# Sixteen multiplies on ScalarE and two wide sums on VectorE, instead of four multiplies and twelve narrow sums, in a mixture-of-experts combine

## Chip, cores and metric

One core of one Trainium2 chip. Times are device microseconds of one launch. Engines are called PE (TensorE), DVE (VectorE), ACT (ScalarE), POOL (GpSimd) and SP (SyncE, which only issues transfers here).

## What is computed

The input is x of 16 x 256 tokens with 128 channels, in float32. Two residual blocks follow one another: a gated linear recurrence, and a mixture of 32 experts of which each token uses four.

```python
x = x + layernorm(recurrence(layernorm(x)))        # gates by two 128x128 matrices, then a scan over time
# second block, xn = layernorm(x)
scores = sigmoid(xn @ gate_w.T)
_, ids = top_k(scores + e_bias, 4)
w = take(scores, ids); w = w / sum(w)              # four weights per token
y[e] = (silu(xn @ w1[e]) * (xn @ w3[e])) @ w2[e]   # for the chosen experts
out = x + layernorm(sum over k of w[k] * y[ids[k]])
```

## The kernel before

The 4096 tokens are 32 tiles of 128 (one token per partition). Four tiles make a group (`GT = 4`), so there are `G = 8` groups, and four groups make a half (`HALVES = 2`).

**First stage.** PE, ACT and DVE run the recurrence and the gating, group by group. As soon as a group's target rows are known, POOL scatters its normalised tokens to DRAM, sorted by expert: 16 indirect transfers a group, one for each tile and choice (L310).

**Expert stage.** For each half, SP loads blocks of 128 sorted rows, PE multiplies them by the experts' matrices, ACT and DVE do the activation, and the results go back to DRAM, to `ys[h]`.

**Gathers.** When a half's results are stored, POOL gathers them back: for each group, choice `k` and tile `j`, one indirect transfer of 128 rows into `yk[h][:, j, k, :]` (L321), 16 for a group and 128 in all, in this order. Gathers of groups 0 to 6 count on one semaphore for each group (`s_yk[g]`), and those of the last group on one for each choice (`s_last[k]`). The first half's gathers run while the second half's experts are still being computed.

**Combine.** After the expert stage of both halves ACT and DVE work through the groups. For each group, ACT (`first_choice`, L497) waits for the gathers and writes `mix = yk[k=0] * weight`, four instructions of 128x128, one for each tile. DVE (`combine`, L909) then adds the other three choices, `mix = yk[k] * weight + mix`, 12 instructions of 128x128. The tile `mix` has three buffers, `mix`, `xn` and `hn`, taken in turn, and by these names the profile shows them. DVE takes statistics (L520, L525), ACT the square root (L513), and DVE the reciprocal and the shift (`inverse` L886, `shift_last` L890). ACT normalises in place (`norm_last`, L504), DVE adds the result to `x_sb` (`add_last`, L895), and SP stores the group. Reciprocal, shift, normalisation and add of a group are done in the middle of the next group's combine: DVE's order in `combine(g)` is sums, `inverse(g-1)`, sums, `shift_last(g-1)`, sums, statistics of g, `add_last(g-1)`, aggregate of g. ACT's order is `first_choice(g)`, `norm_last(g-1)`, square root of g. The last group's sums wait, choice by choice, for its gathers.

Each engine runs its instructions in program order; order and waits are written by hand.

Of the kernel before, what the change touches and what calls it, by code (L numbers as in the profile page):

```python
# [5 lines left out]
ALU = mybir.AluOpType  # L6
ACT = mybir.ActivationFunctionType
# [8 lines left out]
K = 4  # L16
GT = 4
# [6 lines left out]
def sandwich_kernel(nc: bass.Bass, x, Wi, bi, Wr, br, cap, gate_w, w1, w3, w2, e_bias, out, xs, ys):  # L24
# [3 lines left out]
    G = TILES // GT  # L28
    GH = G // HALVES
    TH = TILES // HALVES  # L30
# [11 lines left out]
    with ExitStack() as ctx:  # L42
        def sb(name, shape, dt=F32):
            return ctx.enter_context(nc.sbuf_tensor(name, shape, dt))

        def sem(name):
            return ctx.enter_context(nc.semaphore(name))
# [31 lines left out]
        th_all, wt_all = sb("th_all", [P, TILES, E]), sb("wt_all", [P, TILES, K])  # L79
# [36 lines left out]
        yk = [sb(f"yk{h}", [P, TH, K, C]) for h in range(HALVES)]  # L116
        mix = [sb("mix", [P, GT, C]), xn, hn]
# [35 lines left out]
        s_yk, s_last = [sem(f"s_yk{g}") for g in range(G - 1)], [sem(f"s_last{k}") for k in range(K)]  # L153
        l_mix, a_first, c_ve, c_std, c_rstd, c_shift, a_last, c_fin = (sem(n) for n in (
            "l_mix", "a_first", "c_ve", "c_std", "c_rstd", "c_shift", "a_last", "c_fin"))
# [171 lines left out]
        def _(act):  # L327
# [157 lines left out]
            def first_choice(g):  # L485

                h, b = int(g >= GH), g % 3
                act.wait_ge(v_wt, g + 1)
                if g >= 3:
                    act.wait_ge(c_fin, g - 2)  # L490
                if g == G - 1:
                    act.wait_ge(s_last[0], 16 * GT)
                else:
                    act.wait_ge(s_yk[g], 16 * GT * K)
                for j in range(GT):
                    t = g * GT + j
                    ins = act.activation(mix[b][:, j, :], yk[h][:, t - h * TH, 0, :], ACT.Identity, scale=wt_all[:, t, 0:1])  # L497
                ins.then_inc(a_first, 1)
# [9 lines left out]
            for g in range(G):  # L508
                first_choice(g)
                if g:  # L510
                    norm_last(g - 1)
                act.wait_ge(c_ve, g + 1)
                act.activation(std3[:, g % 2, :], mv3[:, g % 2, :, 1], ACT.Sqrt, bias=eps_c[:]).then_inc(c_std, 1)  # L513
# [3 lines left out]
        def _(dve):  # L517
            def bn(source, st):
                for j in range(GT):
                    ins = dve.bn_stats(st[:, j, :], source(j))  # L520
                return ins

            def aggregate(st, mv):
                for j in range(GT):
                    ins = dve.bn_aggr(mv[:, j, :], st[:, j, :])  # L525
                return ins
# [238 lines left out]
            def weigh(g, part):  # L765
# [23 lines left out]
                if part == 6:  # L789
# [12 lines left out]
                                     op0=ALU.max, op1=ALU.add).then_inc(v_ebias, 1)  # L802
# [81 lines left out]
            def inverse(g):  # L884
                dve.wait_ge(c_std, g + 1)
                dve.reciprocal(rstd3[:, g % 2, :], std3[:, g % 2, :]).then_inc(c_rstd, 1)  # L886

            def shift_last(g):
                dve.wait_ge(c_rstd, g + 1)
                dve.scalar_tensor_tensor(out=shift3[:, g % 2, :], in0=mv3[:, g % 2, :, 0], scalar=-1.0,  # L890
                                         in1=rstd3[:, g % 2, :], op0=ALU.mult, op1=ALU.mult).then_inc(c_shift, 1)

            def add_last(g):
                dve.wait_ge(a_last, g + 1)
                dve.tensor_tensor(x_sb[:, g * GT:(g + 1) * GT, :], mix[g % 3][:], x_sb[:, g * GT:(g + 1) * GT, :],  # L895
                                  ALU.add).then_inc(c_fin, 1)

            def combine(g, h):

                b = g % 3  # L900
                dve.wait_ge(a_first, g + 1)
                for k in range(1, K):
                    if g == G - 1:
                        dve.wait_ge(s_last[k], 16 * GT)
                    if k > 1:
                        dve.wait_ge(l_mix, g * K + k - 1)
                    for j in range(GT):
                        t = g * GT + j
                        ins = dve.scalar_tensor_tensor(out=mix[b][:, j, :], in0=yk[h][:, t - h * TH, k, :],  # L909
                                                       scalar=wt_all[:, t, k:k + 1], in1=mix[b][:, j, :],  # L910
                                                       op0=ALU.mult, op1=ALU.add)
                    ins.then_inc(l_mix, 1)
                    if k == 1 and g:
                        inverse(g - 1)
                    if k == 2 and g:
                        shift_last(g - 1)
                dve.wait_ge(l_mix, g * K + K - 1)
                bn(lambda j: mix[b][:, j, :], st3).then_inc(l_mix, 1)
                if g:
                    add_last(g - 1)  # L920
                dve.wait_ge(l_mix, g * K + K)
                aggregate(st3, mv3[:, g % 2, :, :]).then_inc(c_ve, 1)

            for g in range(G):
                combine(g, int(g >= GH))
# [226 lines left out]
```

## Time and profile before

| | |
|---|---|
| time, median of 3 runs | 383.83 us (382.83 to 384.34) |
| profiled execution | 384.0 us, its span 382.1 us |
| busy share of the span | PE 53%, DVE 57%, ACT 53%, POOL 66% |
| chain of waits by engine | POOL 45%, issue 18%, PE 17%, ACT 6%, DVE 5%, DMA 4% |

The span is the time from the first to the last instruction of the profiled execution; its time is 1.9 us longer. The busy shares are means over stages with different limits. An indirect transfer counts as busy on POOL while POOL prepares it; its data land later.

### The profile page before, as it was taken

To read this page: it belongs to the slowest core of one execution; us is meant where nothing else is said; L and a number is where in the kernel's file an instruction comes from. 1 tells how busy PE (TensorE), PEld (TensorE's weight loads), DVE (VectorE), ACT (ScalarE), POOL (GpSimd) and SP (SyncE) were. 2 spreads that over 40 slices of the span, in tenths; PEclk is the share of its full clock that TensorE was granted. 3 is DMA by queue.
4 is the path that set the end of the run, shared out by engine and by line. 5 is a ranking of instruction groups with operands and counts; after the bars stand their busy time and mean duration, and the time that the engine had idled before them with its cause. 6 is when DMAs were issued, how large, how long until landed. Compare 5 with 4: busy or idle time off the path is not lost.

```text
span 382.1 us, 5985 instructions
## 1 busy us (share of the span) xinstructions
PE 204.2 (53%) x1229; PEld 170.6 (45%) x1230; DVE 218.7 (57%) x945; ACT 201.2 (53%) x493; POOL 253.4 (66%) x292
## 2 busy tenths in 40 slices
PE   1564463574474489999995699999940000000000
PEld 0133152353253379999885599999840000000000
DVE  3265668778768638688544167864458644050524
ACT  6857568877975555566552255666543432120412
POOL 3000774777777777777776777777777777777760
PEclk9965656655665559999999599999995555555555
DMA  4999998111111156777764477888751332131311
GB/s 128 317 292 286 274 342 207 50 48 56 48 53 53 48 150 175 205 227 209 220 182 144 121 189 209 224 218 226 194 140 48 106 80 76 55 82 49 82 52 58
DMA packets 86074, 56.59 MB, mean 148 GB/s; under 512 B 8960, under 2 KB 81952, under 8 KB 86048
## 3 DMA queue, kind: packets, MB, share of 16 engines
q1 hardware_dynamic: 56096, 29.01, 27.2%
q0 software_dynamic: 8192, 16.79, 15.8%
q10 hardware_dynamic: 21760, 10.49, 9.5%
q8 instruction: 10, 0.16, 0.2%
q14 instruction: 16, 0.13, 0.1%
HBM read 25.86 MB, written 30.41 MB: 147 GB/s over the span
## 4 chain that ended last, share of the span: by engine, by line
POOL 45%; issue 18%; PE 17%; ACT 6%; DVE 5%; DMA 4%; SPq 3%; POOLq 1%; ACTq 0%; DVEq 0%
POOL xs_dram L310 29%; POOL yk L321 17%; PE bank L1084 5%; PE bank L1103 4%; SPq L235 2%; PE bank L1093 2%; PE bank L1079 2%; ACT xn L331 1%; DMA xb<-xs_dram 1%; DVE st L520 1%; ACT L344 1%; PE bank L973 1%; DMA x_sb<-in_L_attn_x_dram 1%; PE bank L980 1%; ACT hn L331 1%
## 5 line engine op out<-in xcount | busy, mean ns | idle before, releaser
L310 POOL DMA_INDIRECT xs_dram<-xn_all,row_xs x128 | 126.9, 991 | 77.0 <-DVE row_xs L569 38.6
L321 POOL DMA_INDIRECT yk<-ys_dram,row_ys x128 | 123.0, 961 | 40.4 <-issue 38.4
L1084 PE MATMUL bank<-w,xbT 128*128 x320 | 69.2, 341 | 0.0
L823 DVE TENSOR_TENSOR act_a<-silu,bank 128x192 f32<-128x192 f32 x80 | 28.3, 354 | 49.8 <-ACT silu L464 47.9
L1084 PEld LDWEIGHTS bank<-w,xbT 128*128 128x128 f32 x320 | 53.1, 200 | 0.3 <-issue 0.2
L1103 PE MATMUL bank<-w2s,aT 96*128 x320 | 50.2, 279 | 0.1
L461 ACT COPY xbT<-bank 128x256 f32<-128x256 f32 x80 | 29.8, 373 | 37.2 <-PE bank L1079 35.3
L1103 PEld LDWEIGHTS bank<-w2s,aT 96*128 96x128 f32 x320 | 42.0, 191 | 1.8 <-issue 1.5
L464 ACT ACTIVATE silu<-bank 128x192 f32<-128x192 f32 x80 | 26.5, 331 | 26.0 <-PE bank L1084 25.3
L1079 PE MATMUL bank<-ident,xb 128*128 128x128 f32 x160 | 33.7, 290 | 9.0 <-DMA xb<-xs_dram 7.0
L830 DVE COPY yb<-bank 128x256 f32<-128x256 f32 x80 | 33.9, 423 | 5.9 <-PE bank L1103 4.9
L1093 PE MATMUL bank<-ident,act_a 128*96 128x128 f32 x160 | 31.4, 278 | 1.6 <-issue 1.3
L468 ACT COPY aT<-bank 96x256 f32<-96x256 f32 x80 | 28.9, 361 | 3.3 <-PE bank L1093 2.5
L973 PE MATMUL bank<-ident,xn 128*128 128x128 f32 x32 | 8.5, 416 | 37.0 <-ACT xn L331 37.0
L1079 PEld LDWEIGHTS bank<-ident,xb 128*128 128x128 f32 x160 | 21.4, 150 | 11.3 <-DMA xb<-xs_dram 8.6
L973 PEld LDWEIGHTS bank<-ident,xn 128*128 128x128 f32 x32 | 5.4, 207 | 42.9 <-ACT xn L331 42.9
L1093 PEld LDWEIGHTS bank<-ident,act_a 128*96 128x96 f32 x160 | 19.9, 129 | 6.5 <-issue 2.8
L909 DVE SCALAR_TENSOR_TENSOR mix<-yk,wt_all,mix 128x128 f32<-128x128 f32 x36 | 10.3, 348 | 18.3 <-ACT mix L497 18.2
L909 DVE SCALAR_TENSOR_TENSOR xn<-yk,wt_all,xn 128x128 f32<-128x128 f32 x36 | 10.2, 346 | 17.2 <-DMA yk<-ys_dram,row_ys 10.9
L994 PEld LDWEIGHTS bank<-gateT,xn2T 128*128 128x128 f32 x64 | 13.8, 307 | 8.7 <-ACT xn2T L391 6.1
L520 DVE BATCH_NORM_STATS2 st<-x_sb 128x6 f32<-128x128 f32 x64 | 13.9, 280 | 4.9 <-DMA x_sb<-in_L_attn_x_dram 4.6
L967 PE MATMUL bank<-xnT,wrT 128*128 128x512 f32 x16 | 15.8, 1089 | 1.0 <-ACT xnT L386 1.0
(161 smaller groups left out, 363.7 us busy)
## 6 DMA issues: line engine op xcount, KB each, us to landing
xb<-xs_dram SPq DMA_DIRECT2D x160, 64.0 KB
ys_dram<-yb ACTq DMA_DIRECT2D x80, 128.0 KB, 2.9
xs_dram<-zeros SPq DMA_DIRECT2D x2, 2048.0 KB, 13.4
ys_dram<-zeros SPq DMA_DIRECT2D x2, 2048.0 KB, 12.0
x_sb<-in_L_attn_x_dram SPq DMA_DIRECT2D x8, 256.0 KB, 5.6
xs_dram<-xn_all,row_xs POOLq DMA_INDIRECT x128, 2.3
yk<-ys_dram,row_ys POOLq DMA_INDIRECT x128, 2.5
out_dram<-x_sb SPq DMA_DIRECT2D x8, 256.0 KB, 2.3
```

Source lines behind the costliest of these rows:

```text
L310: pool.indirect_dma_start(out=xs[h], out_offset=bass.IndirectOffsetOnAxis(ap=row_xs[:, j, k:k + 1], axis=0), in_=xn2_all[:, j, :], in_offs ...
L321: pool.indirect_dma_start(out=yk[h][:, j - h * TH, k, :], out_offset=None, in_=ys[h], in_offset=bass.IndirectOffsetOnAxis(ap=row_ys[:, j, ...
L461: act.copy(xbT[:, p, :, :].rearrange("c b t -> c (b t)"), ps_xbT[p][:, 0:2 * P]).then_inc(b_xc[h], 1)
L464: act.activation(silu[:, o, :, :], ps_gu[o][:, 0:4 * I].rearrange("t (b w i) -> t b w i", b=2, w=2)[:, :, 0, :], ACT.Silu).then_inc(b_silu ...
L468: act.copy(aT[:, p, :, :].rearrange("i b t -> i (b t)"), ps_aT[p][0:I, 0:2 * P]).then_inc(b_aTc[h], 1)
L823: dve.tensor_tensor(act_a[:, o, :, :], silu[:, o, :, :], ps_gu[o][:, 0:4 * I].rearrange("t (b w i) -> t b w i", b=2, w=2)[:, :, 1, :], ALU ...
L830: dve.tensor_copy(yb[:, (i + 1) % BODY, :, :].rearrange("t b c -> t (b c)"), ps_y[o][:, 0:2 * P]).then_inc(b_yc[h], 1)
L909: ins = dve.scalar_tensor_tensor(out=mix[b][:, j, :], in0=yk[h][:, t - h * TH, k, :], scalar=wt_all[:, t, k:k + 1], in1=mix[b][:, j, :], o ...
L1079: ins = pe.transpose(ps_xbT[p][:, b * P:(b + 1) * P], xb[:, 2 * i + b, :], ident[:])
L1084: ins = pe.matmul(ps_gu[o][:, b * 2 * I:(b + 1) * 2 * I], xbT[:, o, b, :], w13[:, bass.ds(expert(i - 1, b), 1), :, :].rearrange("c a w i - ...
L1093: ins = pe.transpose(ps_aT[p][0:I, b * P:(b + 1) * P], act_a[:, p, b, :], ident[:])
L1103: ins = pe.matmul(ps_y[o][:, b * P:(b + 1) * P], aT[:, o, b, :], w2s[:, bass.ds(expert(i - 3, b), 1), :].rearrange("i a c -> i (a c)"), st ...
```

## The change

In all groups but the last, ACT multiplies all sixteen gathered 128x128 pieces by their weights, in place in `yk`, and no longer writes `mix`. DVE then makes two sums over the four tiles of the group at once: choices 0 and 1 plus choices 2 and 3 (two inputs of 128x1024, in place), and the first half of that plus the second (128x512, into `mix`). Both are scalar_tensor_tensor with the constant 1.0 as scalar. The reciprocal and the shift of the group before stand together between the two sums. ACT's wait for the add of three groups earlier stays in the last group only. The last group's own work is as before.

```diff
                 act.wait_ge(v_wt, g + 1)
-                if g >= 3:
+                if g == G - 1:
                     act.wait_ge(c_fin, g - 2)
-                if g == G - 1:
                     act.wait_ge(s_last[0], 16 * GT)
                 else:
                     act.wait_ge(s_yk[g], 16 * GT * K)
+                    for t in range(g * GT, g * GT + GT):
+                        for k in range(K):
+                            row = yk[h][:, t - h * TH, k, :]
+                            ins = act.activation(row, row, ACT.Identity, scale=wt_all[:, t, k:k + 1])
+                    ins.then_inc(a_first, 1)
+                    return
                 for j in range(GT):
...
                 dve.wait_ge(a_first, g + 1)
-                for k in range(1, K):
-                    if g == G - 1:
-                        dve.wait_ge(s_last[k], 16 * GT)
+                if g < G - 1:
+                    rows = yk[h][:, g * GT - h * TH:(g + 1) * GT - h * TH, :, :]
+                    dve.scalar_tensor_tensor(out=rows[:, :, 0:2, :], in0=rows[:, :, 0:2, :], scalar=1.0, in1=rows[:, :, 2:4, :],
+                                             op0=ALU.mult, op1=ALU.add).then_inc(l_mix, K - 2)
+                    if g:
+                        inverse(g - 1)
+                        shift_last(g - 1)
+                    dve.wait_ge(l_mix, g * K + K - 2)
+                    dve.scalar_tensor_tensor(out=mix[b][:], in0=rows[:, :, 0, :], scalar=1.0, in1=rows[:, :, 1, :],
+                                             op0=ALU.mult, op1=ALU.add).then_inc(l_mix, 1)
+                for k in range(1, K if g == G - 1 else 1):
+                    dve.wait_ge(s_last[k], 16 * GT)
                     if k > 1:
                         dve.wait_ge(l_mix, g * K + k - 1)
```

## Rows read from the trace of the kernel before

**Rows 1.** The page's chain that ended last, shares of the span by line.

```profile
POOL xs_dram L310 29%; POOL yk L321 17%; PE bank L1084 5%; PE bank L1103 4%; SPq L235 2%; PE bank L1093 2%; PE bank L1079 2%; ACT xn L331 1%; DMA xb<-xs_dram 1%; DVE st L520 1%; ACT L344 1%; PE bank L973 1%; DMA x_sb<-in_L_attn_x_dram 1%; PE bank L980 1%; ACT hn L331 1%
```

**Rows 2.** Timeline: first and last gather, and DVE behind (start, us, operation, idle before).

```profile
209.94 0.97 POOL L321 DMA_INDIRECT yk<-ys_dram,row_ys  x1 [1.69 <-DMA ys_dram<-yb]
...
370.75 0.94 POOL L321 DMA_INDIRECT yk<-ys_dram,row_ys  x1 [0.30 <-issue]
373.29 1.14 DVE L909 SCALAR_TENSOR_TENSOR xn<-yk,wt_all,xn 128x128 f32<-128x128 f32 x4 [3.85 <-DMA yk<-ys_dram,row_ys]
...
376.58 0.18 DVE L886 RECIPROCAL rstd<-std 128x4 f32<-128x4 f32 x1 [0.36 <-ACT std L513]
...
378.67 0.69 DVE L895 TENSOR_TENSOR x_sb<-xn,x_sb 128x512 f32<-128x512 f32 x1 [1.71 <-ACT xn L504]
```

**Rows 3.** Stages of L321: stretch, its us, POOL busy (count), granted clock, DMA share.

```profile
284.40:371.70 87.30, 66.49 (x69) 0.51 0.26 71
```

**Rows 4.** Timeline: POOL transfers beside two-input operations of DVE.

```profile
302.11 0.67 DVE L895 TENSOR_TENSOR x_sb<-xn,x_sb 128x512 f32<-128x512 f32 x1
302.20 1.39 POOL L321 DMA_INDIRECT yk<-ys_dram,row_ys  x1 [0.30 <-issue]
...
159.94 0.68 DVE L750 SCALAR_TENSOR_TENSOR ys_shift<-val_all,unpack_all 128x512 f32<-128x512 f32 x1
160.25 1.20 POOL L310 DMA_INDIRECT xs_dram<-xn_all,row_xs  x1 [0.30 <-issue]
...
179.93 0.68 DVE L770 TENSOR_TENSOR hot<-val_all,top_rows 128x512 f16<-128x512 f32 x1
179.97 1.47 POOL L310 DMA_INDIRECT xs_dram<-xn_all,row_xs  x1 [0.30 <-issue]
```

**Rows 5.** Timeline of the first group's combine and the next one's multiplies.

```profile
283.31 1.28 ACT L497 ACTIVATE mix<-yk,wt_all 128x128 f32<-128x128 f32 x4 [2.17 <-DVE yb L830]
284.62 3.49 DVE L909 SCALAR_TENSOR_TENSOR mix<-yk,wt_all,mix 128x128 f32<-128x128 f32 x12 [1.96 <-ACT mix L497]
...
288.22 0.94 POOL L321 DMA_INDIRECT yk<-ys_dram,row_ys  x1 [0.30 <-issue]
...
289.67 1.26 ACT L497 ACTIVATE xn<-yk,wt_all 128x128 f32<-128x128 f32 x4
```

**Rows 6.** Groups by line and shape: busy us, mean ns, idle time before.

```profile
L535 DVE SCALAR_TENSOR_TENSOR biased<-th_all,ebias_half 128x128 f32<-128x128 f32 x8 | 2.3, 292 | 13.6 <-ACT th_all L348 13.6
L630 DVE SCALAR_TENSOR_TENSOR gated<-ti,xnT 128x512 f32<-128x512 f32 x8 | 5.3, 666 | 5.1 <-ACT ti L363 5.1
L331 ACT ACTIVATE xn<-x_sb,shift,rstd 128x128 f32<-128x128 f32 x32 | 13.1, 480 | 0.5 <-DVE shift L530 0.5
L504 ACT ACTIVATE mix<-mix,shift,rstd 128x128 f32<-128x128 f32 x12 | 4.9, 482 | 13.0 <-DVE shift L890 13.0
L497 ACT ACTIVATE mix<-yk,wt_all 128x128 f32<-128x128 f32 x12 | 3.8, 388 | 15.3 <-DMA yk<-ys_dram,row_ys 13.1 <-DVE yb L830 2.2
```

**Rows 7.** Timeline of a later group (2): sums, the reciprocal, the next group's multiplies.

```profile
297.79 1.14 DVE L909 SCALAR_TENSOR_TENSOR hn<-yk,wt_all,hn 128x128 f32<-128x128 f32 x4 [1.53 <-ACT hn L497]
...
298.84 0.17 DVE L886 RECIPROCAL rstd<-std 128x4 f32<-128x4 f32 x1
...
303.31 1.26 ACT L497 ACTIVATE mix<-yk,wt_all 128x128 f32<-128x128 f32 x4
```

**Rows 8.** Timeline of groups 5 and 6: multiplies, and a gather 4.9 us later.

```profile
333.32 1.28 ACT L497 ACTIVATE hn<-yk,wt_all 128x128 f32<-128x128 f32 x4 [13.04 <-DMA yk<-ys_dram,row_ys]
...
338.26 0.94 POOL L321 DMA_INDIRECT yk<-ys_dram,row_ys  x1 [0.30 <-issue]
...
353.34 1.28 ACT L497 ACTIVATE mix<-yk,wt_all 128x128 f32<-128x128 f32 x4 [13.10 <-DMA yk<-ys_dram,row_ys]
...
358.23 0.94 POOL L321 DMA_INDIRECT yk<-ys_dram,row_ys  x1 [0.30 <-issue]
```

## The prediction

> **What bounds the kernel now.** I read the chain of waits first. Its largest shares belong to GpSimd's two lines of indirect transfers, and in the last quarter of the span it is L321 alone, gather behind gather [rows 1]. The timeline of GpSimd shows why: the 128 gathers start at 209.94 us and the last starts at 370.75 us, 0.30 us after the end of the one before it, whatever the other engines do [rows 2]. An undisturbed gather lasts 0.944 us, so one starts every 1.248 us. After the last start come 382.1 - 370.75 = 11.35 us: its landing, the last group's sums, its normalisation and add [rows 2]. So from 209.94 us the end moves only if a gather takes longer or if the 11.35 us change. ACT and DVE, which the change rearranges, finish each of groups 0 to 6 long before GpSimd is done.
>
> The reader should therefore ask one thing of this change: does anything in it touch the gathers? The grouped row of the stretch from 284.4 us shows that something touches them already: 69 gathers are busy for 66.49 us, and 69 x 0.944 would be 65.14, so 1.35 us are lost [rows 3]. Lined up with DVE, the long gathers tell by what. The gather at 302.20 us takes 1.39 us. DVE's add of two SBUF tiles (L895) runs from 302.11 to 302.78, and the gather ends 0.81 us after it. The scatter at 160.25 takes 1.20 us; a scalar_tensor_tensor of two SBUF tiles (L750) runs from 159.94 to 160.62, and the scatter ends 0.83 us after it [rows 4]. A normal gather's 0.944 less 0.82 says that it comes to a point 0.125 us after its start at which it waits for a running DVE operation with two SBUF inputs. I call this its wait point. The scatter at 179.97, whose wait point lies only 0.165 us after the DVE operation's recorded start, was held by 0.5 us [rows 4]. So a hold begins at most 0.165 us after the DVE start and lasts to the DVE end.
>
> In the Trainium skill, "SBUF — State Buffer", section "Who interferes with whom", says that a two-input DVE instruction contends with GpSimd work that reads SBUF, but reports tensor_tensor as not stalling a DMA that GpSimd issues, since writing descriptors needs the other interface. The 1.39 us gather disagrees with the second half; by it the sum below would be about nothing, and that is the second rival.
>
> **The change part by part.** *ACT.* Four multiplies of a group become sixteen. Four take 1.26 us, or 1.28 after an idle wait [rows 5]. One takes 0.388 in the mean [rows 6], so the next follows every (1.26 - 0.388) / 3 = 0.291 us, and sixteen take 1.26 + 12 x 0.291 = 4.75 us (4.77 after a wait). No row has in-place multiplies with a scale alone. Normalisations in place take 482 ns and those into another tile 480 [rows 6], so in place is costed at nothing; the upper bound is that heavier form's whole 0.48 us for each, or 7.7 us. I take the multiply's own pace.
>
> *DVE.* Twelve sums of 128x128, 3.49 us in one piece [rows 5], become two. A scalar_tensor_tensor with a constant scalar takes 0.292 us at 128 columns and 0.666 at 512 [rows 6]. The line through both gives 1.17 us for 1024 columns; twice the 512 form, 1.33, is the upper bound. I take 1.17 and, for the second sum, 0.67. DVE loses 3.49 - 1.84 = 1.65 us a group, which is worth nothing at the end: DVE is idle there.
>
> *The wait.* DVE now starts on a group 4.75 + 0.03 us after ACT does, where it was 1.31 us [rows 5]. Behind it on DVE stand the reciprocal, the shift, the statistics and the add of the group before; ACT's next group waits for the variance. Reciprocal to add takes 378.67 - 376.58 = 2.09 us, and the reciprocal begins 0.09 us before the sum in front of it ends [rows 2, 7]. So the add (0.67 us) runs from E + 2.00 to E + 2.67, with E the end of the wide sum. From the add's end to ACT's next multiply took 303.31 - 302.78 = 0.53 us [rows 4, 7], so that starts at E + 3.20, and a group's cycle is 4.78 + 1.17 + 3.20 = 9.15 us, against (303.31 - 289.67) / 2 = 6.82 before [rows 5, 7]. From 283.31 us five cycles end near 329, before group 5's gathers have landed (333.32 in the old run [rows 8]), so groups 5 and 6 again wait for their gathers and the longer cycle is hidden behind GpSimd. The last group's first multiply comes 9.15 us after group 6's data, near 365 us by the sum below, and ends by 367. DVE's first sum there waits for the gathers of the second rows, the last of which is the eighth from the end: it starts at 370.75 - 8 x 1.248 = 360.8 and lands 373.29 - 370.75 = 2.54 us later [rows 2], at 367.3 with the same delay; the last lands at 377.3. So the 11.35 us tail stays. If that cover were gone, each us would cost one.
>
> *The dropped wait* on the add of three groups earlier costs and gives nothing: DVE itself now writes the tile, behind that add.
>
> *The gathers.* The wide sum is nearly as long as the 1.248 us between wait points, so most of them catch one. Group by group:
> - Group 0: multiplies from 283.31 to 288.08, sum 288.11 to 289.28. The gather of 288.22 has its wait point at 288.345: held 0.94 us [rows 5]. Its successor starts at 290.40.
> - Group 1: the second sum ends at 289.98; from the end of the sums to the next multiply took 289.67 - 288.11 = 1.56 us [rows 5], so multiplies run from 291.54 to 296.29 and the sum from 296.32 to 297.49. The fifth gather after 290.40 waits at 296.765: held 0.73. After a held gather the next wait points are E + 1.245 and E + 2.493. The second sum, some E + 0.25 to E + 0.92, catches neither; the add catches the second: 0.18.
> - Groups 2 to 4: after the add's hold, wait points fall at E + 3.915 and every 1.248 us on, the fifth at E + 8.907. The next sum ends at E + 9.15: held 0.24. With the add's 0.18 this repeats: 3 x 0.42 = 1.26.
> - Groups 5 and 6 start when their own last gather lands, so their phase to GpSimd is fixed. Now the wait points fall 338.385 - 333.32 = 5.065 and 358.355 - 353.34 = 5.015 us after the first multiply [rows 8]; the sum runs from 4.80 to 5.97. Held 0.91 and 0.96, and 0.18 for each add.
>
> Together 0.94 + 0.91 + 1.26 + 1.09 + 1.14 = 5.34 us. The old stretch lost 1.35, which goes with the old phases. The gathers end 4.0 us later, and with them the kernel: 384.0 + 4.0 = 388.0 us against the profiled execution. The median of the three runs is 0.17 below it, so I forecast **387.8 us**. All holds scale with the wide sum: at 1.33 us the total is 1.1 more. The four middle groups have the least sure phase; each wide sum there holds between 0 and about 1.1 us (its whole length less a short onset), which for the four is 1.4 us less or 3 more than I count.
>
> **The rivals.**
> *The phase slips (ends not slower).* In groups 0, 5 and 6 the wait point lies only 0.235, 0.265 and 0.215 us after the sum's start. A hold sets in at most 0.165 us after the start, so if sixteen multiplies take 0.05 to 0.27 us longer than 4.77 (a pace of 0.295 to 0.31 us instead of 0.291), the gather passes before the hold begins, and the next wait point comes when the sum is over. That takes away 0.94 + 0.91 + 0.96 = 2.8 us and leaves 1.2: 385.0 us, within 0.5% of before. For it speaks that the pace rests on runs of four; against it, that these runs agree to 0.02 us and that the middle groups shift too, mostly towards longer holds.
> *The wide sums don't hold the gathers*, because what holds is only the plain add, or some other trait. Then the narrow sums' share of the 1.35 us goes, at most 1.35 - 0.45, the hold of the add at 302.11 alone, and nothing takes its place: 382.9 to 383.8 us, say 383.5. Against it stands the L750 row.
> *ACT becomes the bound.* Its last group's multiply would have to start after 377.3 - 3.7 = 373.6 us (itself and two runs of sums, 1.26 + 2 x 1.2 us, ahead of the last landing). With seven cycles from 283.31 us that is a cycle of 12.9, so multiplies of 8.5 us a group or 0.53 each. At 0.6 each the cycle is 14.0 and the end 7.7 us later than forecast, 395.5. Even the upper bound of 0.48 stays below.
> *Faster.* All of the holds that could go are worth 1.35 us, 0.35%.
>
> **How the numbers follow.** This kernel's three runs span 1.5 us, so less than 0.5% (1.9 us) can't be told from no change. Forecast with its holds near 4 us net (2 to 6): 0.73. Phase slip: 0.13, half of it above 385.75. No hold by the wide sums: 0.09. ACT as the bound: 0.02. Slower for another cause: 0.01. Faster for a reason unseen: 0.02. Range 385.0 (the slip) to 390.0 (388.0 with the longer sum, or two middle groups at their worst). Slower: 0.73 + 0.06 + 0.03 = 0.82, taken as 0.79 with the rest put to no change for what I have not thought of: same 0.18, faster 0.03.
>
> **What would show it.** In the new profile the gathers from 284 us on should be busy for some 4 us more, with about one of 1.2 to 1.9 us for each of groups 0 to 6, each ending 0.82 us after a wide sum's end; the wide sum should take 1.17 us and the sixteen multiplies 4.75; the stretch after the last gather's start should still be 11.35 us. I am wrong if gathers run at 0.944 us beside wide sums, if the sums are much shorter or longer, or if the last group's sums wait for ACT instead of the gathers.

## The result, and the profile after

The changed kernel takes 386.11 us (median of 39 runs, 383.96 to 388.56), the kernel before 383.98 us (39 runs). The ratio is 1.0060, with a 95% interval of 1.0048 to 1.0072: slower by 0.6%, and by 2.1 us between the medians. The forecast was 387.8 us in a range of 385.0 to 390.0. The profiled execution took 386.45 us with a span of 384.5 us, against 384.0 and 382.1 before.

The page's chain of the changed kernel, by line, answers to [rows 1]; the gathers' share has risen from 17% to 18%:

```profile
POOL xs_dram L310 28%; POOL yk L321 18%; PE bank L1099 7%; PE bank L1118 5%; PE bank L1108 2%; PE bank L1094 2%; ACT xn L331 1%; DVE st L526 1%; ACT L344 1%; PE bank L988 1%; DMA x_sb<-in_L_attn_x_dram 1%; PE bank L995 1%; ACT hn L331 1%; DMA xs_dram<-xn_all,row_xs 1%; DMA yk<-ys_dram,row_ys 1%
```

The gathers from 284.4 us on, grouped (count, busy us, mean ns, idle before), first of the kernel before, then of the changed one:

```profile
L321 POOL DMA_INDIRECT yk<-ys_dram,row_ys x69 | 66.5, 964 | 21.0 <-issue 20.7 <-DMA ys_dram<-yb 0.3
```

```profile
L321 POOL DMA_INDIRECT yk<-ys_dram,row_ys x69 | 69.0, 1000 | 21.0 <-issue 21.0
```

As many gathers, with the same idle time between them, are busy 2.5 us longer. That is the whole difference: the span grew by 2.4 us, the last gather starts at 373.20 instead of 370.75 us, and what follows its start takes 384.5 - 373.20 = 11.3 us as before. Busy time moved just as the change intends: ACT from 201.2 to 225.5 us, DVE from 218.7 to 209.5. Neither shows in the end.

The timeline of GpSimd and DVE in the changed kernel shows where the 2.5 us lie. Group 1 first, then one of the three alike groups 2 to 4, then groups 5 and 6 (they answer to [rows 4, 8]):

```profile
295.30 1.23 DVE L910 SCALAR_TENSOR_TENSOR yk<-yk 128x1024 f32<-128x1024 f32 x1 [5.10 <-ACT yk L498]
295.63 1.70 POOL L321 DMA_INDIRECT yk<-ys_dram,row_ys  x1 [0.30 <-issue]
298.52 0.69 DVE L901 TENSOR_TENSOR x_sb<-mix,x_sb 128x512 f32<-128x512 f32 x1 [0.21 <-ACT mix L510]
298.89 1.13 POOL L321 DMA_INDIRECT yk<-ys_dram,row_ys  x1 [0.30 <-issue]
...
304.60 1.22 DVE L910 SCALAR_TENSOR_TENSOR yk<-yk 128x1024 f32<-128x1024 f32 x1 [5.10 <-ACT yk L498]
305.33 1.32 POOL L321 DMA_INDIRECT yk<-ys_dram,row_ys  x1 [0.31 <-issue]
307.82 0.69 DVE L901 TENSOR_TENSOR x_sb<-xn,x_sb 128x512 f32<-128x512 f32 x1 [0.21 <-ACT xn L510]
308.19 1.13 POOL L321 DMA_INDIRECT yk<-ys_dram,row_ys  x1 [0.30 <-issue]
...
339.48 1.28 DVE L910 SCALAR_TENSOR_TENSOR yk<-yk 128x1024 f32<-128x1024 f32 x1 [12.05 <-ACT yk L498]
339.50 0.94 POOL L321 DMA_INDIRECT yk<-ys_dram,row_ys  x1 [0.30 <-issue]
...
359.43 1.23 DVE L910 SCALAR_TENSOR_TENSOR yk<-yk 128x1024 f32<-128x1024 f32 x1 [15.69 <-ACT yk L498]
359.54 1.93 POOL L321 DMA_INDIRECT yk<-ys_dram,row_ys  x1 [0.30 <-issue]
```

Group 1's wide sum ends at 296.53 and the gather beside it at 297.33, 0.80 us later; group 6's at 360.66 and 361.47, 0.81 later. The adds do the same: 299.21 and 300.02. Group 6's gather alone loses 0.99 us. Group 5's is not held, although it runs beside a sum just like it: its wait point, 339.625, comes 0.145 us after the sum's start, and group 6's, 359.665, comes 0.235 us after.

### The profile page after: what moved, and what is told of

Same layout as the page of the kernel before. It is cut to its first block, busy times and chain, and to the rows that moved or that the text cites. A ratio compares the mean times of both kernels' runs of the same rounds, so it can differ in the third digit from the quotient of the medians.

```text
span 384.5 us, 6006 instructions
## 1 busy us (share of the span) xinstructions
PE 202.6 (53%) x1229; PEld 169.4 (44%) x1230; DVE 209.5 (54%) x875; ACT 225.5 (59%) x577; POOL 255.3 (66%) x292
## 4 chain that ended last, share of the span: by engine, by line
POOL 46%; PE 20%; issue 17%; ACT 6%; DVE 5%; DMA 3%; SPq 1%; POOLq 1%; ACTq 0%; DVEq 0%
POOL xs_dram L310 28%; POOL yk L321 18%; PE bank L1099 7%; PE bank L1118 5%; PE bank L1108 2%; PE bank L1094 2%; ACT xn L331 1%; DVE st L526 1%; ACT L344 1%; PE bank L988 1%; DMA x_sb<-in_L_attn_x_dram 1%; PE bank L995 1%; ACT hn L331 1%; DMA xs_dram<-xn_all,row_xs 1%; DMA yk<-ys_dram,row_ys 1%
## 5 line engine op out<-in xcount | busy, mean ns | idle before, releaser
L321 POOL DMA_INDIRECT yk<-ys_dram,row_ys x128 | 125.5, 980 | 41.0 <-issue 38.4
L498 ACT ACTIVATE yk<-yk,wt_all 128x128 f32<-128x128 f32 x112 | 33.4, 385 | 19.3 <-DMA yk<-ys_dram,row_ys 17.3
L910 DVE SCALAR_TENSOR_TENSOR yk<-yk 128x1024 f32<-128x1024 f32 x7 | 8.7, 1238 | 53.7 <-ACT yk L498 53.7
L1009 PEld LDWEIGHTS bank<-gateT,xn2T 128*128 128x128 f32 x64 | 12.2, 271 | 8.7 <-ACT xn2T L391 6.1
```

What stands on the lines that cost most here:

```text
L321: pool.indirect_dma_start(out=yk[h][:, j - h * TH, k, :], out_offset=None, in_=ys[h], in_offset=bass.IndirectOffsetOnAxis(ap=row_ys[:, j, ...
L498: ins = act.activation(row, row, ACT.Identity, scale=wt_all[:, t, k:k + 1])
```

## The experiments

Each run is compared with runs of the kernel before on the same chip; those had medians of 383.6, 384.0 and 383.9 us in the three sets below. "Lost" is the busy time of the gathers from 284.4 us on beyond 0.944 us each: 1.4 us before, 3.9 us in the changed kernel.

**One SBUF input for the wide sum.** Everything of the change stays, but ACT puts half of the products into PSUM.

```diff
-                            ins = act.activation(row, row, ACT.Identity, scale=wt_all[:, t, k:k + 1])
+                            to = pair[:, t - g * GT, k, :] if k < 2 else row      # pair: two PSUM banks
+                            ins = act.activation(to, row, ACT.Identity, scale=wt_all[:, t, k:k + 1])
...
-                    dve.scalar_tensor_tensor(out=rows[:, :, 0:2, :], in0=rows[:, :, 0:2, :], scalar=1.0, in1=rows[:, :, 2:4, :],
+                    dve.scalar_tensor_tensor(out=rows[:, :, 0:2, :], in0=pair, scalar=1.0, in1=rows[:, :, 2:4, :],
```

> The changed kernel, but ACT writes the products of choices 0 and 1 to PSUM, so the wide sum of 128x1024 reads one input from SBUF and one from PSUM; ACT's sixteen multiplies, the order and the waits are unchanged. Theory (the gathers are held by DVE operations with two SBUF inputs): no gather is held by the wide sum; the second sum and the adds go on holding for some 1.0 us together instead of 3.7 us in the stretch after 284 us, and the time falls by 2 to 2.9 us against the changed kernel, to 383.2 to 384.2 us. Rival (the loss comes from ACT's 112 multiplies, or from DVE starting later on each group): nothing changes, 386.1 us, and long gathers remain beside the wide sums. If gathers are held by any long DVE operation whatever its inputs, also 386.1 us.

Measured: 382.90 us, ratio 0.9985 (0.9969 to 1.0001) to before, so some 2.9 us under the changed kernel by the two ratios. The sum in the group table of this kernel, and both of its gathers from 284 us on that took over 0.95 us, with the operation beside the first; between them stand a wide sum and the gather that met it:

```profile
L913 DVE SCALAR_TENSOR_TENSOR yk<-bank_all,yk 128x1024 f32<-128x1024 f32 x7 | 8.6, 1225 | 50.2 <-ACT yk L501 50.2
```

```profile
297.20 0.68 DVE L919 SCALAR_TENSOR_TENSOR xn<-yk 128x512 f32<-128x512 f32 x1
297.29 1.41 POOL L323 DMA_INDIRECT yk<-ys_dram,row_ys  x1 [0.30 <-issue]
...
314.48 1.22 DVE L913 SCALAR_TENSOR_TENSOR yk<-bank_all,yk 128x1024 f32<-128x1024 f32 x1 [5.10 <-ACT yk L501]
315.24 0.94 POOL L323 DMA_INDIRECT yk<-ys_dram,row_ys  x1 [0.30 <-issue]
...
340.22 1.09 POOL L323 DMA_INDIRECT yk<-ys_dram,row_ys  x1 [0.30 <-issue]
```

The sum is as wide as in the changed kernel and as long (1.225 us), and none of the seven holds a gather. What is left comes from the second sum (it still reads two SBUF tiles) and one add. ACT's sixteen multiplies and the later start of DVE are all there, so neither is what made the change slower. In four of the seven a gather came to its wait point 0.245 to 0.885 us after the sum's start and took 0.94 or 0.95 us, as at 315.24 us; in the other three a wait point fell within the sum's first 0.17 us, which shows little. The theory's sign and size held: the gain was at the upper end of what was expected, though the time itself came out 0.3 us under the 383.2 to 384.2 us.

**Fewer multiplies, same sums.**

```diff
+                            if (t - g * GT) * K + k >= 7:
+                                continue
                             ins = act.activation(row, row, ACT.Identity, scale=wt_all[:, t, k:k + 1])
```

> The changed kernel with only the first seven of a group's sixteen multiplies (nine pieces stay unweighted, so the sums are of unweighted rows); the two wide sums are unchanged. Theory: what counts is where the wide sums fall between the gathers. With seven multiplies the sums of groups 0, 1, 4, 5 and 6 begin shortly before a gather's wait point (0.25 to 0.5 us) and hold it for 0.75 to 0.97 us, those of groups 2 and 3 for about 0.25 us, the adds for 0.2 us each: some 6.3 us lost in all (4.5 to 7), against 3.7 us in the changed kernel. So less work on ACT makes the kernel slower: 388.5 us (387.0 to 389.5). Rival (ACT's added multiplies cost the time): three added multiplies a group instead of twelve, a quarter of the 2.1 us, 384.5 us.

Measured: 388.27 us, ratio 1.0119 (1.0101 to 1.0137). Less work on ACT makes the kernel slower, twice as far from before as the change itself. The grouped row and its longest gathers (groups 1, 4, 5 and 6):

```profile
L321 POOL DMA_INDIRECT yk<-ys_dram,row_ys x70 | 71.1, 1016 | 21.3 <-issue 21.0 <-DMA ys_dram<-yb 0.3
```

```profile
291.69 1.58 POOL L321 DMA_INDIRECT yk<-ys_dram,row_ys  x1 [0.30 <-issue]
...
317.10 1.94 POOL L321 DMA_INDIRECT yk<-ys_dram,row_ys  x1 [0.30 <-issue]
...
338.26 1.89 POOL L321 DMA_INDIRECT yk<-ys_dram,row_ys  x1 [0.30 <-issue]
...
359.36 1.83 POOL L321 DMA_INDIRECT yk<-ys_dram,row_ys  x1 [0.30 <-issue]
```

Lost: 71.1 - 70 x 0.944 = 5.0 us, not the 6.3 that was worked out, but inside its bounds; group 0 held nothing. Nine multiplies fewer in each of the seven groups would have to make the kernel faster if their cost were the cause, so that rival falls.

**The phase alone: fifteen or seventeen multiplies in groups 5 and 6.**

```diff
+                            if g > GH and t == g * GT and k == 0:      # fifteen
+                                continue
...
+                    if g > GH:                                         # seventeen
+                        for i in range(1):
+                            ins = act.activation(ti[:, 0:P], ident[:], ACT.Identity, scale=wt_all[:, t, k:k + 1])
```

> The changed kernel with fifteen multiplies instead of sixteen in groups 5 and 6 alone (one piece of each stays unweighted). Theory: the wide sums of both groups begin 0.29 us earlier against the gathers, some 0.43 to 0.53 us before a wait point, and end 0.7 to 0.8 us after it: each of the two holds one gather for 0.7 to 0.8 us. Rival (no phase in it): both groups hold as in the changed kernel's profile, 0 in group 5 and 0.99 us in group 6, or no gather at all.

> The changed kernel with a seventeenth multiply in groups 5 and 6 alone (of a constant tile into an unused one). Theory: the wide sums of both groups begin 0.29 us later, just after a wait point, and are nearly over at the next: each holds a gather for 0 to 0.2 us, so a little more work on ACT takes away group 6's 0.99 us hold. Rival (no phase in it): holds as in the changed kernel's profile, 0 in group 5 and 0.99 us in group 6, or longer ones.

> The changed kernel with fifteen multiplies in groups 5 and 6, timed. Theory: both groups hold 0.7 to 0.8 us and their adds 0.2 us, so 386.8 to 388.5 us: over the changed kernel's 386.1 and some 1.5 us over the form with seventeen. Rival (ACT's work counts): at or under the changed kernel's time.

> The changed kernel with seventeen multiplies in groups 5 and 6, timed. Theory: both groups lose 0.2 us at the sum and 0.2 at the add instead of up to 1.2, so 385.0 to 386.0 us, under the changed kernel and some 1.5 us under the form with fifteen. Rival (ACT's work counts): at or over the changed kernel's time.

The gathers beside the sums of groups 5 and 6, with fifteen:

```profile
340.75 1.68 POOL L321 DMA_INDIRECT yk<-ys_dram,row_ys  x1 [0.30 <-issue]
...
361.65 1.73 POOL L321 DMA_INDIRECT yk<-ys_dram,row_ys  x1 [0.30 <-issue]
```

and with seventeen:

```profile
340.36 1.15 POOL L321 DMA_INDIRECT yk<-ys_dram,row_ys  x1 [0.30 <-issue]
...
360.73 1.10 POOL L321 DMA_INDIRECT yk<-ys_dram,row_ys  x1 [0.30 <-issue]
```

Fifteen multiplies cost 0.74 and 0.79 us, seventeen 0.21 and 0.16, as worked out from the phase; the second profile of each says the same within 0.1 us. Timed, fifteen took 387.39 us (ratio 1.0089, 1.0062 to 1.0116) and seventeen 386.37 us (1.0069, 1.0043 to 1.0094). The difference, 1.0 us, has the expected sign, but the intervals overlap, and seventeen did not come out under the changed kernel as I expected. Its profile shows one reason: group 0 lost 1.03 us there (a gather of 1.97 us at 288.77). The phase is shown by the traces, not by these times.

**The changed kernel, profiled twice more.**

> The changed kernel, unaltered, profiled once more. Theory: in groups 1 to 4 the phase between DVE and the gathers feeds back on itself, so the holds of groups 2 to 4 repeat the first profile (0.38 us for the sum, 0.19 for the add). In groups 5 and 6 the wait point lies within 0.1 us of the point where a hold sets in, so each of them either loses about nothing or about 1 us, and group 0 anything from 0 to 1.1 us: the gathers end where these fall, between 1 and 5 us after those of before. Rival (a fixed cost of the change): the same long gathers as in the first profile, group 5 none and group 6 1.93 us.

> The changed kernel, unaltered, profiled a third time: as for the second profile; holds of 0.38 and 0.19 us in groups 2 to 4, and of groups 5 and 6 each either about 0 or about 1 us.

The gathers of groups 0, 2 (sum and add) and 6 in the second profile, and the first of them in the third:

```profile
288.49 1.82 POOL L321 DMA_INDIRECT yk<-ys_dram,row_ys  x1 [0.30 <-issue]
...
306.68 1.30 POOL L321 DMA_INDIRECT yk<-ys_dram,row_ys  x1 [0.30 <-issue]
309.53 1.14 POOL L321 DMA_INDIRECT yk<-ys_dram,row_ys  x1 [0.30 <-issue]
...
359.70 1.98 POOL L321 DMA_INDIRECT yk<-ys_dram,row_ys  x1 [0.30 <-issue]
```

```profile
288.19 1.97 POOL L321 DMA_INDIRECT yk<-ys_dram,row_ys  x1 [0.30 <-issue]
```

Groups 2 to 4 repeat to 0.02 us. Group 0 is free: 0, 0.88 and 1.03 us in the three profiles, because its start hangs on the end of the expert stage and not on a gather. My expectation that groups 5 and 6 would change from run to run missed: group 5 lost nothing and group 6 1.0 us in all three, so their phase is more exact than I gave it credit for. Lost in all: 3.9, 5.0 and 5.3 us; the three executions took 386.45, 386.69 and 389.20 us (the gathers also began at different times, 209.93, 208.93 and 211.32 us). With these starts the sums close: against the profile before (first gather at 209.94 us, 1.4 us lost) the second profile's span should be 1.0 us shorter by its start and 3.6 longer by its holds, together 2.6, and is 2.7 us longer; the third's should be 1.4 and 3.9 longer, together 5.3, and is 5.2.

**Length, or a second SBUF input?** One reduce over the four products in place of both sums.

```diff
+                    dve.tensor_reduce(mix[b][:], rows.rearrange("p j k c -> p j c k"), AX_X, ALU.add).then_inc(l_mix, K - 1)
```

> The changed kernel with one tensor_reduce over the four products (one SBUF input, 2048 elements a partition, some 2.2 us) in place of the two wide sums; ACT's sixteen multiplies stay. Theory (two SBUF inputs hold, length alone does not): no gather is long beside the reduce although it is nearly twice as long as the wide sum; only the adds still hold, some 0.2 to 1.2 us in all. 383.0 to 384.0 us, 2 to 3 us under the changed kernel. Rival (a long DVE operation holds gathers whatever its inputs): most reduces catch a gather, about 1.1 us each, and the time is over 388 us.

Measured: 383.46 us, ratio 0.9989 (0.9977 to 1.0000). A reduce and the three gathers that start while it runs:

```profile
298.69 3.63 DVE L913 TENSOR_REDUCE xn<-yk 128x512 f32<-128x2048 f32 x1
...
298.92 0.94 POOL L321 DMA_INDIRECT yk<-ys_dram,row_ys  x1 [0.30 <-issue]
300.17 0.94 POOL L321 DMA_INDIRECT yk<-ys_dram,row_ys  x1 [0.30 <-issue]
301.42 0.94 POOL L321 DMA_INDIRECT yk<-ys_dram,row_ys  x1 [0.30 <-issue]
```

The reduce takes 3.63 us, not the 2.2 I expected, three times the wide sum, and holds nothing. Only three gathers from 284 us on are longer than 0.95 us, all beside the adds. So it is the second SBUF input and not the length. The Trainium skill says in "SBUF — State Buffer", section "Who interferes with whom", that on trn2 tensor_reduce never contends with GpSimd; these rows agree.

**No such input at all.** The kernel before with its `mix` tiles in PSUM; the reduce form with the same; and the kernel before with only the normalised tile in PSUM.

```diff
-        mix = [sb("mix", [P, GT, C]), xn, hn]
+        mix = [bank[i][:].rearrange("p (j c) -> p j c", c=C) for i in (0, 1, 4)]
```

> The kernel before with its three mix tiles in PSUM, so that its narrow sums, the normalisation and the add read at most one SBUF tile; the order and the counts are those of before. Theory: every gather from 284 us on takes 0.94 us, the 1.4 us lost there are gained: 382.2 to 382.8 us, if the last group's stretch behind the gathers stays near 11.3 us. Rival (the long gathers beside adds come from something else, SBUF traffic or the output transfers): long gathers stay and the time is that of before, 383.8 us.

> The one-reduce form of the changed kernel with the mix tiles in PSUM as well: sixteen multiplies on ACT, one reduce on DVE, the add from PSUM. Theory: no hold is left, as with the mix tiles in PSUM alone, and the two kernels take the same time, 382.2 to 382.8 us, although they divide the work quite differently: what ACT and DVE do there is hidden. Rival (ACT's added multiplies cost something of their own): this one is slower than the other by up to 2 us.

> The kernel before with only the normalised tile in PSUM, so that the add alone loses its second SBUF input; the narrow sums are as before. Theory: the adds' share of the 1.4 us goes and the narrow sums' stays (0.1 to 0.6 us, short holds of at most 0.29 us each): 382.5 to 383.3 us, and no gather longer than 1.25 us after 284 us. Rival: as before, 383.8 us.

| kernel | us | ratio to before (95%) |
|---|---|---|
| before, mix in PSUM | 382.26 | 0.9962 (0.9948 to 0.9977) |
| reduce, mix in PSUM | 382.59 | 0.9961 (0.9948 to 0.9974) |
| before, normalised tile in PSUM | 382.27 | 0.9956 (0.9942 to 0.9971) |

The grouped gathers of the first, then of the second:

```profile
L321 POOL DMA_INDIRECT yk<-ys_dram,row_ys x68 | 64.2, 944 | 20.7 <-issue 20.7
```

```profile
L321 POOL DMA_INDIRECT yk<-ys_dram,row_ys x69 | 65.1, 943 | 21.0 <-issue 21.0
```

Without operations of two SBUF tiles every gather of that stretch takes 0.94 or 0.95 us. Both kernels beat the one before by 0.4% and, by the ratios, the changed one by 1.0%, with the work divided between ACT and DVE in opposite ways: the division is worth nothing at the end. In the third the longest gather took 1.07 us and seven of them lost 0.7 us beside narrow sums; its time is 0.2 us under the 382.5 to 383.3 us expected, and the three times can't be told apart.

## Why the prediction came out as it did

**The bound and the mechanism** were right. GpSimd's gathers set the end, the tail behind them kept its 11.3 us, the last group's sums waited for gathers and not for ACT, and the wide sums cost time by holding gathers. The experiments with one SBUF input and with a reduce show the mechanism itself. The second rival, that wide sums hold nothing, fell, and with it the half of the Trainium skill's rule that stood behind it: in "SBUF — State Buffer", section "Who interferes with whom", tensor_tensor is said not to stall GpSimd's DMAs, and here the adds did, as at 298.89 us.

**The size** was too large: 4.0 us of added delay worked out, 2.5 in the first profile and 2.1 between the medians. The two other profiles have 3.6 and 3.9 us, and that these come so near the sum is luck: group 5's missing 1.0 us is largely made up by longer holds in groups 1 to 4. Hold by hold, in us:

| group | worked out | first profile | the two others |
|---|---|---|---|
| 0 | 0.94 | 0 | 0.88, 1.03 |
| 1 | 0.73 + 0.18 | 0.76 + 0.19 | 0.87 + 0.20, 0.88 + 0.19 |
| 2 to 4 | 3 x (0.24 + 0.18) | 3 x (0.38 + 0.19) | as the first |
| 5 | 0.91 + 0.18 | 0 + 0.08 | 0 + 0.08, 0 + 0.07 |
| 6 | 0.96 + 0.18 | 0.99 + 0.19 | 1.04 + 0.19 in both |

**The step that failed** is the phase of groups 5 and 6. The prediction took DVE's start as "4.75 + 0.03 us after ACT" and the gathers' places from the kernel before ("their phase to GpSimd is fixed"), and both were off by up to a tenth of a microsecond. The multiplies took 4.76 us as worked out (4.78 after a wait, against 4.77), but the wide sum's recorded start comes 0.10 us after their end, not 0.03. Groups 2, 5 and 6 of the changed kernel (their sums at 304.60, 339.48 and 359.43 are shown above):

```profile
299.74 4.76 ACT L498 ACTIVATE yk<-yk,wt_all 128x128 f32<-128x128 f32 x16
...
334.60 4.78 ACT L498 ACTIVATE yk<-yk,wt_all 128x128 f32<-128x128 f32 x16 [6.84 <-DMA yk<-ys_dram,row_ys]
...
354.55 4.78 ACT L498 ACTIVATE yk<-yk,wt_all 128x128 f32<-128x128 f32 x16 [10.48 <-DMA yk<-ys_dram,row_ys]
```

So both sums start 4.88 us after the first multiply instead of 4.80. The wait points moved as well: 5.025 instead of 5.065 us after the first multiply in group 5, and 5.115 instead of 5.015 in group 6. Group 5's thus lies 0.145 us behind the sum's start instead of 0.265, and group 6's 0.235 instead of 0.215. The prediction could only say that a hold begins at most 0.165 us after; here 0.145 was too early. Neither shift explains this alone: with the later start only, group 5 would stand at 0.185 and be held, and group 6 at 0.135 and pass. The two other profiles agree in kind: 0.105 and 0.135 in group 5, 0.195 in group 6 both times. What moves the wait points by up to 0.1 us stays open.

So the first rival, the slipped phase, happened in group 5 in all three profiles and in group 0 in the first. It was priced as all three groups at once, from slower multiplies; in fact it took one or two of them, from DVE's later start and the moved wait points. Group 0 I took for fixed; it is a draw between 0 and 1 us, which the range should have named.

Why the hand-over took 0.10 us stays open too. The 0.03 was read from narrow sums whose scalar comes from a tile, but a constant scalar is not what makes the difference. In the kernel before, an operation of this form on 512 columns starts 0.03 us after ACT's end:

```profile
31.85 0.69 ACT L363 ACTIVATE ti<-bank,bias_i 128x512 f32<-128x512 f32 x1
32.57 0.69 DVE L630 SCALAR_TENSOR_TENSOR gated<-ti,xnT 128x512 f32<-128x512 f32 x1 [2.58 <-ACT ti L363]
```

**Smaller terms.** The wide sum took 1.22 us where nothing met it (1.17 worked out), and the cycle 299.74 - 290.43 = 9.31 us (9.15), which lengthened the holds of groups 2 to 4 by 0.14 us each. The second sum (0.68) and the add's place (2.0 us after the wide sum's end) were as read.

**Left open.** The kernel before was profiled once, so how much its own holds vary isn't known. The difference of the medians, 2.1 us, lies under the 2.5, 3.6 and 3.9 us of the three profiles; how often group 0 is held in the timed runs, and when their gathers begin, isn't known either. By time the holds of the kernel before are worth about 0.4%, 1.5 us, as the PSUM form shows, which is near the 1.4 us of its profile.

## What to carry to other kernels

When GpSimd's indirect transfers set the end, ask of each DVE operation that runs beside them how many of its tensor inputs lie in SBUF, before asking how long it is. Here one input moved to PSUM, or a form with one input, took the cost away; making the operation wider and rarer did not. And where two engines run in fixed rhythms, a tenth of a microsecond decides whether a hold costs nothing or its whole length, so price such holds as draws, not as sums.

## What was not expected of the hardware

The order of arrival decides who waits: group 5's sum, met by a gather's wait point 0.145 us after its start, took 1.28 us instead of 1.22, and the gather its 0.94. The Trainium skill has this in "SBUF — State Buffer", section "Who interferes with whom" (issue order, not the shape of the operation, decides who blocks), and the rows agree, though the DVE lost only 0.06 us. Where the turn comes is not sharp in the records. In the run with one reduce, an add that starts at 313.87 us holds a gather whose wait point comes 0.155 us later (it takes 1.47 us); in the run with one SBUF input, an add that starts at 317.69 us does not hold one that comes 0.165 us later, and takes 0.76 us itself instead of 0.69.

The reduce of 2048 elements with the summed ones 512 bytes apart took 3.63 us, 1.77 ns an element, where the wide scalar_tensor_tensor took 1.2 ns a column and the narrow reduce over neighbouring elements in the kernel before 0.676 us for 512, or 1.32 ns. A reduce of 16 elements took 0.170 us there, so each of the 496 more cost 1.02 ns. Whether the distance is the cause was not tried.
